# Windowed attention on one core: the bias of V moves from a product of ones on TensorE to an addition on GpSimd

## The edit

The matmul of ones, its constants, its two loads of the bias and VectorE's preparation of them are gone. The first of the three products of each pair of windows now opens its part of the PSUM bank. GpSimd adds the bias (one value a partition) in place to mixed, after VectorE's scale_rows of the group and before the group's add_image; in GpSimd's queue this stands at the head of a step, ahead of split_max.

```diff
--- before.py
+++ after.py
@@ -70,9 +70,6 @@
         w_t = sb("w_t", [C, 3, C])
         w_hi, w_lo = sb("w_hi", [C, 3, C], f16), sb("w_lo", [C, 3, C], f16)
         bias = sb("bias", [C, 3])
-        bias_line = sb("bias_line", [PC + 1, C])
-        bias_rows = sb("bias_rows", [C, C], f16)
-        ones_rows = sb("ones_rows", [C, 2, PITCH], f16)
         ident = sb("ident", [C, C])
         ident16 = sb("ident16", [C, ROWS2], bf16)
         even_odd = sb("even_odd", [C, 2])
@@ -113,7 +110,7 @@
         loaded = [None] + [sem(f"loaded_image_{b}") for b in range(1, B)]
         w_loaded, stored = sem("w_loaded"), sem("stored")
         consts, sized, fitted = sem("consts"), sem("sized"), sem("fitted")
-        line_loaded, line_ready = sem("line_loaded"), sem("line_ready")
+        bias_added = sem("bias_added")
         ident_made, copies_made, picks_found, picks_made = (sem(n) for n in ("ident_made", "copies_made", "picks_found", "picks_made"))
         w_transposed, w_scaled, w_split, scales_ready = (sem(n) for n in ("w_transposed", "w_scaled", "w_split", "scales_ready"))
         pool_chain, dve_chain, agg_chain = sem("pool_chain"), sem("dve_chain"), sem("agg_chain")
@@ -180,8 +177,6 @@
                 load_rows(0, n * rows + SHIFT, rows, loaded0[n], n * rows)
             load_rows(0, H - rows + SHIFT, rows - SHIFT, loaded0[PIECES - 1], H - rows)
             load_rows(0, 0, SHIFT, loaded0[PIECES - 1], H - SHIFT)
-            for row in (0, PC):
-                sp.dma_start(bias_line[row:row + 1, :], b_qkv[2 * C:3 * C].rearrange("(o c) -> o c", o=1)).then_inc(line_loaded, 16)
             load_rows(1, SHIFT, H - SHIFT, loaded[1], H)
             load_rows(1, 0, SHIFT, loaded[1], 2 * H - SHIFT)
 
@@ -250,20 +245,14 @@
             nc.gpsimd.memset(q_masks[:, :, 2 * Q_LEN:], 0.0).then_inc(consts, 1)
             nc.gpsimd.memset(neg_halves[:, :, :], 0.0).then_inc(consts, 1)
             nc.gpsimd.memset(sum_rows[:, :, :, :, :, :], 0.0).then_inc(consts, 1)
-            nc.gpsimd.memset(bias_rows[:, :], 0.0).then_inc(consts, 1)
-            nc.gpsimd.memset(ones_rows[:, :, :], 0.0).then_inc(consts, 1)
-            pool.wait_ge(consts, 17)
+            pool.wait_ge(consts, 15)
             for a in range(PAIRS):
                 for e in range(2):
                     nc.gpsimd.memset(sum_rows[0:TOK, a, e, :, 2 * a, e], 1.0 / R_SCALE).then_inc(consts, 1)
-            nc.gpsimd.memset(ones_rows[0:1, :, 0:TOK], 1.0).then_inc(consts, 1)
-            pool.wait_ge(consts, 26)
-            nc.gpsimd.memset(ones_rows[PC:PC + 1, :, 0:TOK], 1.0).then_inc(consts, 1)
-            pool.wait_ge(consts, 27)
             for a in range(PAIRS):
                 for e in range(2):
                     nc.gpsimd.memset(sum_rows[PITCH:PITCH + TOK, a, e, :, 2 * a + 1, e], 1.0 / R_SCALE).then_inc(consts, 1)
-            pool.wait_ge(consts, 35)
+            pool.wait_ge(consts, 31)
             pool.wait_ge(w_scaled, 6)
             nc.gpsimd.tensor_tensor(w_lo[:, :, :], w_t[:, :, :], w_hi[:, :, :], ALU.subtract).then_inc(w_split, 1)
 
@@ -296,8 +285,13 @@
                 nc.gpsimd.tensor_tensor(neg_halves[:, :, GW:2 * GW], neg_max[:, par, :, :], neg_halves[:, :, 0:GW],
                                         ALU.subtract).then_inc(neg_split, 1)
 
+            def add_bias(g, half):
+                pool.wait_ge(mixed_done, g + 2)
+                pool.sem_inc(waited, 1)
+                nc.gpsimd.tensor_scalar(mixed[:, half, :, :], mixed[:, half, :, :], bias[:, 2:3], None, ALU.add).then_inc(bias_added, 1)
+
             def add_image(g, t, half):
-                pool.wait_ge(mixed_done, g + 2)
+                pool.wait_ge(bias_added, g + 1)
                 if half == 0:
                     wait(pool, stored, 32 * (t - 1))
                 pool.sem_inc(waited, 1)
@@ -309,6 +303,8 @@
                 last.then_inc(add_done, 1)
 
             def step(g, n, par):
+                if live(g - 3):
+                    add_bias(g - 3, 1 - par)
                 if live(g - 1):
                     split_max(g - 1, 1 - par)
                 if live(g):
@@ -483,14 +479,6 @@
                 chain(nc.vector.tensor_scalar(exp_scale[:, :], size_all[:, 0:1], size_all[:, 1:2], None, ALU.mult))
                 nc.vector.tensor_scalar(exp_scale[:, :], exp_scale[:, :], float(HD) ** -0.5 / X_SCALE ** 2, None,
                                         ALU.mult).then_inc(scales_ready, 1)
-                dve.wait_ge(line_loaded, 32)
-                dve.wait_ge(consts, 35)
-                for row in (slice(0, 1), slice(PC, PC + 1)):
-                    chain(nc.vector.tensor_scalar(bias_line[row, :], bias_line[row, :], fit[row, 2:3], X_SCALE, ALU.mult, ALU.mult))
-                    last = nc.vector.tensor_copy(bias_rows[row, :], bias_line[row, :])
-                chain(last)
-                row = slice(PC, PC + 1)
-                nc.vector.tensor_tensor(bias_rows[row, :], bias_line[row, :], bias_rows[row, :], ALU.subtract).then_inc(line_ready, 1)
 
             def take_stats(at, chunk):
                 nc.vector.bn_stats(stats[:, bass.ds(chunk, 1), :].rearrange("p o s -> p (o s)"),
@@ -690,7 +678,7 @@
             last.then_inc(w_transposed, 1)
             pe.wait_ge(w_scaled, 6)
             pe.wait_ge(w_split, 1)
-            pe.wait_ge(consts, 35)
+            pe.wait_ge(consts, 31)
             pe.wait_ge(copies_made, 1)
             pe.wait_ge(picks_made, GW + 1)
 
@@ -710,17 +698,13 @@
                 last.then_inc(q_mm, 1)
 
             def project_v(g, par):
-                if isinstance(g, int) and g == 0:
-                    pe.wait_ge(line_ready, 1)
                 wait(pe, v_evac, g)
                 wait(pe, mixed_done, g - 1)
-                nc.tensor.matmul(psum[:, V_BANK, :].rearrange("p (a d) -> p a d", a=PAIRS), ones_rows[:, :, :].rearrange("p s k -> p (s k)"),
-                                 bias_rows[:, None, :].broadcast_to([C, PAIRS, C]), start=True, stop=False, skip_group_check=True)
                 for a in range(PAIRS):
                     for n, (wv, xs) in enumerate(products):
                         last = nc.tensor.matmul(psum[:, V_BANK, a * C:(a + 1) * C],
                                                 xs[:, par, 2 * a:2 * a + 2, :].rearrange("p w k -> p (w k)"),
-                                                wv[:, 2, :], start=False, stop=n == 2, skip_group_check=True)
+                                                wv[:, 2, :], start=n == 0, stop=n == 2, skip_group_check=True)
                 last.then_inc(v_mm, 1)
 
             def row_scores(g, par, j):
```

## The computation

```python
# x: (4, 128, 112, 112) float32; w_qkv: (384, 128); b_qkv: (384,)
def _gn(v, G=32, eps=1e-05):          # group normalisation, 32 groups of 4 channels
    g = v.reshape(B_, G, C_ // G, H_, W_)
    m, s = g.mean((2, 3, 4)), g.var((2, 3, 4))
    return ((g - m) / sqrt(s + eps)).reshape(v.shape)

def _L0_conv_ref(x, w_qkv, b_qkv):    # WS = 7, HEADS = 8, hd = 16, SHIFT = 3
    xs = roll(x, (-SHIFT, -SHIFT))
    qkv = einsum('bchw,oc->bohw', xs, w_qkv) + b_qkv[None, :, None, None]
    q, k, v = windows_of_49_tokens_by_head(qkv)
    attn = softmax(einsum('bxyhqd,bxyhkd->bxyhqk', q, k) / sqrt(hd))
    out = einsum('bxyhqk,bxyhkd->bxyhqd', attn, v)
    return roll(back_to_image(out), (SHIFT, SHIFT))

x + _L0_conv_ref(_gn(x), w_qkv, b_qkv)
```

## The kernel as it stood

| what | value |
|---|---|
| median of 3 runs | 965.36 us (963.44 to 965.49) |
| the profiled execution, its own time | 963.83 us |
| its span in the profile | 962.0 us |
| mean granted TensorE clock | 0.981 |
| TensorE (PE) busy | 897.0 us, 93% |
| VectorE (DVE) busy | 737.9 us, 77% |
| ScalarE (ACT) busy | 655.8 us, 68% |
| GpSimd (POOL) busy | 596.9 us, 62% |
| chain that ended last | PE 87%, DVE 7%, issue 3%, the rest 1% each or less |
| of that chain, L717 (the product of ones) | 3% |
| POOL L284, k_hi from k, 128x392, 128 times | mean 532 ns |
| POOL L293, idle before it, for DVE L576 | 290.3 us |

### One profiled run, no edit

The page is one execution under the profiler, slowest core; times in us unless marked ns, Lnnn a source line. Parts: engine busy times, 40 slices in busy tenths (PEclk is TensorE's granted clock), DMA queues, the critical chain, the costliest instruction groups (busy, mean ns, idle before and its releaser), DMA issues.

```text
span 962.0 us, 104413 instructions
## 1 busy us (share of the span) xinstructions
PE 897.0 (93%) x46595; PEld 723.9 (75%) x46595; DVE 737.9 (77%) x1404; ACT 655.8 (68%) x1297; POOL 596.9 (62%) x1067
## 2 busy tenths in 40 slices
PE   0489999999999999999999999999999999999984
PEld 0367888887788888887788888888778888888863
DVE  8567878787887878788887878787877777777752
ACT  2356777777677777777677777777667777777652
POOL 1436666665666666666666666666666666666641
PEclk9979999999999999999999999999999999999996
DMA  9402112211211221122121000000000000000001
GB/s 371 173 4 67 50 50 67 67 49 51 67 50 50 67 67 46 54 67 67 34 67 50 29 21 33 33 26 24 34 27 24 33 33 26 24 33 33 24 29 37
DMA packets 29920, 51.96 MB, mean 54 GB/s; under 512 B 3650, under 2 KB 28868, under 8 KB 29764
## 3 DMA queue, kind: packets, MB, share of 16 engines
q1 hardware_dynamic: 29892, 51.59, 15.2%
HBM read 25.89 MB, written 25.69 MB: 54 GB/s over the span
## 4 chain that ended last, share of the span: by engine, by line
PE 87%; DVE 7%; issue 3%; POOL 1%; DMA 1%; ACT 1%; SPq 0%; POOLq 0%; DVEq 0%; ACTq 0%
PE psum L737 17%; PE psum L789 12%; PE psum L757 11%; PE psum L775 10%; PE psum L721 8%; PE psum L709 8%; PE psum L702 8%; PE psum L801 4%; PE psum L764 4%; PE psum L717 3%; PE psum L744 2%; DVE neg_max L576 2%; DVE stats L496 2%; DVE q_halves L561 1%; DMA image<-in_x_dram 1%
## 5 line engine op out<-in xcount | busy, mean ns | idle before, releaser
L374 ACT ACTIVATE probs_t<-psum,exp_scale 128x800 f32<-128x800 f32 x256 | 223.2, 923 | 179.6 <-PE psum L764 179.6
L576 DVE TENSOR_REDUCE neg_max<-psum 100x16 f32<-100x784 f32 x256 | 249.4, 974 | 44.7 <-PE psum L737 19.9
L293 POOL TENSOR_SCALAR neg_halves<-neg_max 100x32 bf16<-100x32 f32 x128 | 60.4, 472 | 290.3 <-DVE neg_max L576 290.3
L737 PEld LDWEIGHTS psum<-k_hi,q_masks 32*128 32x128 f16 x8192 | 175.6, 91 | 47.6 <-issue 46.4
L737 PE MATMUL psum<-k_hi,q_masks 32*128 32x49 f16 x8192 | 198.4, 179 | 4.5 <-issue 2.5
L737 PE MATMUL psum<-k_lo,q_masks 32*128 32x49 f16 x4096 | 182.9, 179 | 0.0
L737 PEld LDWEIGHTS psum<-k_lo,q_masks 32*128 32x128 f16 x4096 | 161.2, 91 | 0.0
L306 POOL TENSOR_TENSOR stage<-mixed,image 128x343 f32 (+7 forms) x256 | 144.2, 582 | 10.2 <-DVE mixed L601 6.8
L351 ACT ACTIVATE xn<-image,shift_c,rstd_c 128x21 f32 (+6 forms) x256 | 131.9, 572 | 8.7 <-DVE shift_c L556 6.9
L757 PE MATMUL psum<-q_masks,k_hi 32*64 32x100 f16 x8192 | 129.5, 220 | 6.4 <-issue 3.8
L789 PE MATMUL psum<-probs_t,v_rows 64*32 64x100 f32 x8192 | 131.8, 253 | 1.2 <-issue 1.2
(11 more groups left out here) (120 smaller groups left out, 1865.4 us busy)
## 6 DMA issues: line engine op xcount, KB each, us to landing
out_dram<-stage SPq DMA_DIRECT2D x64, 224.0 KB, 2.1
out_dram<-stage SPq DMA_DIRECT2D x64, 168.0 KB, 1.9
image<-in_x_dram SPq DMA_DIRECT2D x32, 224.0 KB, 2.6
image<-in_x_dram SPq DMA_DIRECT2D x1, 6104.0 KB, 27.2
image<-in_x_dram SPq DMA_DIRECT2D x34, 168.0 KB, 2.5
image<-in_x_dram SPq DMA_DIRECT2D x6, 896.0 KB, 9.7
image<-in_x_dram SPq DMA_DIRECT2D x1, 728.0 KB, 14.2
w_nat<-in_L_conv_w_qkv_dram SPq DMA_DIRECT2D x1, 192.0 KB, 2.5
```

The costliest lines, as they stand in the source:

```text
L374: nc.scalar.activation(probs_t[:, 2 * u:2 * u + 2, :, :].rearrange("p h a q -> p h (a q)"), psum[:, COL_BANKS[u], 0:PAIRS * ROWS2], ACT.Ex ...
L576: nc.vector.tensor_reduce(neg_max[:, par, 2 * j:2 * j + 2, :], psum[0:ROWS2, ROW_BANKS, 0:GT] .rearrange("p h (w k) -> p h w k", k=TOK), A ...
L737: last = nc.tensor.matmul(psum[:, ROW_BANKS.start + h - 2 * j, w * TOK:(w + 1) * TOK], q_masks[rows, par, low + w * ROWS2:low + w * ROWS2 ...
```

## A guess before measuring

TensorE, busy 93% of the span, was taken to bound the kernel; 965.4 - 28 + 5 + 4 + 0.6 = 947 us, taken as 945 because the 0.05 us loss was guessed high, range 937 to 955 us.

## Measured

Change in run time: -0.41%.

The changed kernel took 961.01 us (median of 7 runs, 959.16 to 962.23) beside 965.37 us for the kernel before; the ratio is 0.9959, with a 95% interval of 0.9947 to 0.9971. It is 4.4 us faster, where 20 us were forecast. Its profiled execution took 960.44 us, with a span of 958.3 us.

A forecast was written before the change was run, and what follows sets the result against it.

The forecast's parts named there:

- the product of ones: On TensorE's chain with 0.22 us in every step; taken away 128 times, at most 28 us.
- the wait for the exponentials: At sum_keys: exponentials end at 505.72 us, sum_keys would start at about 505.81; part of 0.05 us given back a step.
- two near waits: TensorE's waits for the exponentials and the split maxima: together give back 0.05 us in about 108 steps, some 5 us.
- The other near wait, the split maxima: At L744: maxima done at 506.63 us, used at 506.87; slack 0.24 us, of which the change takes 0.22.
- The addition in the steady steps: On GpSimd, about 0.53 us inside 2.22 us of idle time, before the maximum ends; costs the steps nothing.
- The strongest rival of the forecast: Late or long addition pushes the maxima's split: L744 0.3 us later a step, 37 us, 1002 us; slower had chance 0.08.
- The addition elsewhere: GpSimd's addition outside the steady steps: some 0.6 us once at the very end.
- The steps in which the maxima were already late: At L744, 20 steps already wait for the split; there 0.22 us returns as a longer wait, 4 us in all.

The follow-up runs named there:

- a pair of kernels whose sums over keys spread out to 1.39 us: Exponentials in the other order and sum_keys in two halves, on the changed kernel (1028.78 us) and on the kernel before (1039.52 us).

## Looking back

### Why the prediction was wrong

The forecast was 945 us, 20 us faster; the kernel became 4.4 us faster, 965.37 to 961.01 us. The direction was right. The main cause of the small gain is that TensorE, freed of 0.22 us a step, runs into ScalarE's exponentials: the steady step falls by 0.09 us instead of 0.22, from 6.89 to 6.79 us. The second cause is that GpSimd's addition costs some 5 us at the three changes of image and at the end.

**What the product of ones was worth.** The forecast said 0.22 us of TensorE's chain in every step. That holds where nothing else is near: with the second exponential made 0.17 us shorter the changed kernel took 948.77 us and its steady step 6.70 us, where the kernel before with the same edit kept 6.88 us. In a pair of kernels whose sums over keys spread out to 1.39 us the difference was 0.21 us in the last 32 steady steps, which TensorE alone bounds.

**What the wait for the exponentials gives back: the step that failed.** The forecast guessed 0.05 us a step for two near waits together; it is 0.13 us at the exponentials alone, in 110 steps 14 us instead of 5. The forecast even called its guess high and took 2 us off the sum for it, where it was low. It set the end of the exponentials, 505.72 us in the kernel before, against 505.81 us, when TensorE would be free, which looks like 0.09 us to spare. Two things were left out. TensorE starts on a result of ScalarE only 0.14 us after it ends. This stood in the chain of the kernel before, at its end, where nothing hides it:

```profile
942.57 0.93 ACT probs_t L374
943.50 0.14 issue
943.63 1.53 PE psum L775 x64
```

And a product that TensorE has waited for starts without the overlap that it has behind its neighbour: in the kernel before the first of the sums over keys starts 0.07 us ahead of its neighbour's end, and behind the wait it doesn't, so they take 0.91 us of the chain instead of 0.84. That makes 0.06 us of waiting and 0.07 us of stretching, and 0.22 - 0.13 = 0.09 us is what the steps show. With the second exponential 0.17 us shorter both are gone, and the step is 6.70 us. The step is now a closed loop through both engines. From the start of the sums at 504.04 to their next start at 510.84 the changed kernel needs 6.80 us: TensorE works until the scores are ready at 508.90, then the exponentials run from 508.95 to 510.70, and the handoff ends at 510.84. The 1.29 us of projections and the 0.60 us of other scores that TensorE does meanwhile are inside this time, so taking more work from them would shorten nothing; this follows from the loop and was not run.

**The other near wait, the split maxima, was not met.** They end at 511.54 us in the changed kernel and are used at 511.75. Because the sums start late, the time to spare is as long as before, 0.21 us beside 0.24. Only with the shorter exponential does this wait begin to show, with 0.03 us.

**The addition in the steady steps: right, on a wrong duration.** It was forecast at 0.53 us by the split of K, and takes 1.27 us. The row that it was sized by has two immediates, and the addition reads one value a partition from a tile. With immediates the addition took 0.52 us. It found room even so, since GpSimd sat idle for 2.2 us, but only just: it ends at 510.87 us, about when the split of the maxima begins. That the mis-sized addition fitted was luck. It costs the steady step nothing: without the addition the steady step is 6.80 us, with it 6.79. The strongest rival of the forecast, an addition that pushes the split of the maxima and costs 37 us, did not come about.

**The addition elsewhere: missed.** The forecast said that it costs the steps nothing, and 0.6 us once at the end. At each of the three changes of image it holds four of VectorE's small operations, from 0.19 and 0.17 us to 0.48, 0.40, 0.51 and 0.51, which makes 1.2 us on the chain each time. The twelve steps of the three changes took 96.0 us beside 92.0; of these 4.0 us, 0.35 are no cost of the addition, as one of the changes was 0.35 us shorter than the other two in the profiled execution of the kernel before. With the addition left out, they are back at their old durations and the kernel took 955.56 us; with the addition at 0.52 us it took 957.6 us. What was held were operations with two tensors in SBUF and one with a single float32 tensor in SBUF; a reduction that ran during the addition kept its 0.19 us, and the maximum, which reads PSUM, its 0.97. The Trainium skill says of GpSimd, in GPSIMD Engine Reference, section Key points, that it "Shares its SBUF interfaces with VectorE", with contention for VectorE instructions that have two SBUF inputs or run in a 2-port mode. The trace agrees, with 0.48 us against 0.19 for the operation of two tensors in SBUF and 0.19 us as before for the reduction of one.

At the end the addition stands on the chain by itself:

```profile
951.56 0.16 issue
951.72 1.27 POOL mixed L291
953.03 0.13 issue
953.17 0.88 POOL stage L300
```

This is 1.27 us and one more handoff of 0.13 us, 1.4 us where 0.6 were forecast. The part of the span from the last groups on grew by 2.2 us; the other 0.8 us were not traced to a cause, and 0.4 us of them are there without the addition too. Nor was the 0.5 us at the start, which isn't the addition's either: without it the stretch up to the fifth group takes 76.0 us, beside 75.8 with it.

**The steps in which the maxima were already late.** The forecast counted 20 steps in which TensorE already waited for the maxima and let 0.22 us return in each. They were 10, because the view that it read counts the weight load and the matmul of a step as two waits; that is 2 us in the sum. Nine of them lie at the changes of image, and there it holds that nothing is won: without the addition the steps at the changes of image take 92.4 us, as in the kernel before (92.0), although the product of ones is gone from their twelve steps.

The sum by what was measured in the two profiled executions: 110 steady steps give 10.4 us, which is 0.22 less 0.13 us in each; the changes of image take back 4.0 us, the last addition 1.4 us, and the start (0.5 us) and the rest of the end (0.8 us) 1.3 us. That leaves 3.7 us between the spans of 962.0 and 958.3 us, and 4.4 us between the medians.

### What to carry to other kernels

Before time is taken from the busiest engine, follow the loop through the next engine and add its handoffs: here TensorE's 0.22 us were worth 0.09, because 1.75 us of exponentials with 0.19 us of handoffs had almost the same length as the TensorE work beside them, 1.89 us. An end of one engine's row set against the start of another's isn't slack until the handoff is taken off, and it can be read where nothing hides it, such as in the last steps of the trace. Work moved to an idle engine has to be sized by a row of the same form, and looked for in the stretches where its neighbours are on the chain, not only in the steady step.

### What the hardware showed that was not expected

GpSimd's operation of a tensor and a scalar over 128x392 float32 took 1.27 us with the scalar read from a tile and 0.52 us with immediates, 2.4 times as long. The Trainium skill (GPSIMD Engine Reference, section Engine selection) says of elementwise work with one input on GpSimd, beside VectorE, that it is "roughly line-rate". VectorE's operation of a tensor and a value a partition over 128x400 float16 takes 0.42 us here; GpSimd's 0.52 us with immediates is near that, and its 1.27 us with a value a partition is not.

Small VectorE operations of 0.17 to 0.19 us came to 0.39 to 0.51 us while such an operation ran on GpSimd; a reduction of one tensor kept its 0.19 us. Long ones felt it too: the two masks that overlap its end took 1.00 us together instead of 0.76 in each of the 110 steady steps, off the chain. With the addition at 0.52 us, or without it, they kept 0.76. This is most of the 30 us by which VectorE is busier in the changed kernel.

Sixty-four float32 products took 0.84 us when four groups of 32 output partitions took turns in the loop, and 1.39 us when two groups did and then the other two; why was not tested.
